# Layer 1 of a two-layer masked convolution: the differences of neighbouring rows on GpSimd instead of VectorE

**Profiler page.** One profiled execution on the slowest core, in us unless ns is written; L12 is line 12 of the kernel. 1 busy time (PEld: TensorE's weight loads), 2 busy tenths in 40 slices (PEclk: granted clock), 3 DMA queues, 4 the chain that ended last, 5 costly groups with the idle time before them and its releaser, 6 DMA issues.

```text
span 407.2 us, 6255 instructions; the slowest of 8 cores (403.6 to 407.2 us)
## 1 busy us (share of the span) xinstructions
PE 379.9 (93%) x2332; PEld 247.3 (61%) x2332; DVE 282.7 (69%) x612; ACT 210.5 (52%) x268; POOL 69.0 (17%) x182
## 2 busy tenths in 40 slices
PE   4999999999954999999999999999999989899994
PEld 2895757777732655556555655555566656675684
DVE  2167788457598798999888447244999987853443
ACT  2341945877820776898577741215546653422222
POOL 1220411102000017221433002130000100010123
PEclk9988999999995999999999999999999998999999
DMA  7999999999934997617396000559999995333333
GB/s 214 312 314 317 319 324 322 344 337 325 343 125 72 289 173 174 163 60 233 76 269 172 1 2 0 188 117 206 222 209 200 208 270 184 137 124 150 142 130 105
DMA packets 15806, 80.16 MB, mean 197 GB/s; under 512 B 1952, under 2 KB 4384, under 8 KB 15008
## 3 DMA queue, kind: packets, MB, share of 16 engines
q1 hardware_dynamic: 15776, 79.77, 68.6%
HBM read 61.94 MB, written 34.59 MB: 237 GB/s over the span
## 4 chain that ended last, share of the span: by engine, by line
PE 56%; DMA 18%; DVE 12%; SPq 7%; ACT 3%; issue 3%; POOL 0%; POOLq 0%; DVEq 0%; ACTq 0%
PE psum L1130 39%; DMA big<-xu 18%; PE psum L1266 13%; SPq L558 6%; DVE bn L856 4%; PE psum L1317 2%; PE psum L1287 1%; DVE big L996 1%; DVE store L1101 1%; SPq L567 1%; DVE big L1093 1%; DVE big L1094 1%; ACT big L798 1%; DVE store L996 1%; ACT store L749 0%
## 5 line engine op out<-in xcount | busy, mean ns | idle before, releaser
L1130 PE MATMUL psum<-store,wparts 128*128 128x376 f16 (+21 forms) x804 | 130.2, 320 | 0.0
L1130 PE MATMUL psum<-store,bands 128*128 128x384 f32 (+23 forms) x384 | 118.0, 456 | 4.3 <-POOL store L625 4.3
L1130 PEld LDWEIGHTS psum<-store,wparts 128*128 128x128 f16 x804 | 76.5, 97 | 50.8
L1130 PEld LDWEIGHTS psum<-store,bands 128*128 128x128 f32 x384 | 72.2, 201 | 37.7 <-issue 14.0
L1266 PE MATMUL psum<-store,wparts 128*128 128x336 f16 (+26 forms) x618 | 62.9, 255 | 5.3 <-DVE big L1094 3.8
L798 ACT ACTIVATE big<-psum,sc 128x352 f32<-128x352 f32 (+14 forms) x29 | 20.8, 718 | 73.5 <-PE psum L1266 38.2
L1266 PEld LDWEIGHTS psum<-store,wparts 128*128 128x128 f16 x618 | 43.2, 98 | 20.5 <-issue 6.2
L856 DVE BATCH_NORM_STATS2 bn<-store 128x6 f32<-128x512 f32 (+4 forms) x88 | 43.4, 563 | 14.1 <-POOL store L625 14.1
L856 DVE BATCH_NORM_STATS2 bn<-big 128x6 f32<-128x512 f32 (+1 forms) x48 | 29.5, 680 | 27.7 <-DMA big<-xu 27.6
L718 ACT ACTIVATE store<-store,sc 128x128 f32<-128x128 f32 (+15 forms) x32 | 37.2, 1195 | 13.9 <-DMA store<-xl 13.7
L697 ACT ACTIVATE store<-psum 128x128 f32<-128x128 f32 (+10 forms) x22 | 17.6, 803 | 35.9 <-PE psum L1130 29.2
(11 more groups left out here) (211 smaller groups left out, 407.3 us busy)
## 6 DMA issues: line engine op xcount, KB each, us to landing
big<-xu SPq DMA_DIRECT2D x16, 1023.5 KB, 25.6
out_u<-xu SPq DMA_DIRECT2D x16, 1023.5 KB, 18.2
store<-xl SPq DMA_DIRECT2D x2, 1032.0 KB, 12.5
store<-xl SPq DMA_DIRECT2D x2, 968.0 KB, 26.4
out_l<-big SPq DMA_DIRECT2D x2, 960.0 KB, 10.4
store<-xl SPq DMA_DIRECT2D x2, 904.0 KB, 26.5
store<-xl SPq DMA_DIRECT2D x2, 840.0 KB, 29.1
out_l<-big SPq DMA_DIRECT2D x2, 832.0 KB, 16.7
```

The lines of the kernel that those rows point to most:

```text
L1130: ins = T.matmul(out[:, t:t + cnt, o:o + width], wt, src[:, :, p0:p0 + width], start=b not in seen, stop=last_of[b] == n)
```

**Starting point.**

| what | value |
|---|---|
| median of 3 runs | 408.32 us (408.16 to 409.25) |
| profiled execution | 409.02 us, span 407.2 us |
| TensorE busy | 379.9 us (93%) |
| VectorE busy | 282.7 us (69%) |
| ScalarE busy | 210.5 us (52%) |
| GpSimd busy | 69.0 us (17%) |
| chain that ended last | TensorE 56%, DMA 18%, VectorE 12% |

**Reference program.**

```python
# x: (1, 16, 2048, 2048) f32; one 6 x 11 filter per channel and layer
def conv(x, weight):
    m = tril(ones(2048, 2048))
    y = conv_general_dilated(where(m, x, 0), weight[:, None], (1, 1),
                             ((5, 0), (5, 5)), feature_group_count=16)
    return where(m, y, 0)

def gn(v):   # 8 groups of two channels: a core holds one whole group
    return (v - mean(v)) / sqrt(var(v) + 1e-5)   # over the group

x = x + conv(gn(x), w0)     # layer 0
x = x + conv(gn(x), w1)     # layer 1
```

**Modification.** The three instructions that form the differences of one chunk move from VectorE's queue to GpSimd's. On VectorE they stood behind a slot's copies and low parts, for the next slot's two chunks. On GpSimd the first two chunks are done before the correction of step 0, once the sums of layer 1 are ready, and the others behind the correction of each step. The waits on the low parts of chunk k - 2 and the signal to ScalarE stay the same.

```diff
@@ gpsimd
+            def differences(k):
+                v, e = raw_of(*SPLITS[k]), e_stage(k)
+                if k >= 2:
+                    pool.wait_ge(s_flo, k - 1)
+                G.tensor_tensor(e[:, :, 1:], odds(v)[:, :, :-1], evens(v)[:, :, 1:], ALU.subtract)
+                link(G.tensor_scalar(e[:, :, 0:1], evens(v)[:, :, 0:1], -1.0, None, ALU.mult))
+                G.tensor_tensor(odds(v), odds(v), evens(v), ALU.subtract).then_inc(s_diff, 1)
+
+            def stage_differences(s):
+                for k in splits_after(s):
+                    differences(k)
+
+            pool.wait_ge(s_sums1, 1)
+            stage_differences(SPLIT_SLOT0)
             pool.wait_ge(s_fix1, 1)
             for s, (ch, q) in enumerate(STEPS1):
...
                 if q < FE:
                     v = diagonal(*out_at(s), q, first, last)
                     G.tensor_tensor(v, v, fix1[:, ch, 0:4].unsqueeze(1).broadcast_to([P, last - first, 4]), ALU.add).then_inc(s_fixed, 1)
+                    if s >= SPLIT_SLOT0:
+                        stage_differences(s + 1)
                     continue
...
                 ins.then_inc(s_fixed, 1)
+                stage_differences(s + 1)
@@ vector
-            def differences(k):
-                v, e = raw_of(*SPLITS[k]), e_stage(k)
-                if k >= 2:
-                    dve.wait_ge(s_flo, k - 1)
-                V.tensor_tensor(e[:, :, 1:], odds(v)[:, :, :-1], evens(v)[:, :, 1:], ALU.subtract)
-                link(V.tensor_scalar(e[:, :, 0:1], evens(v)[:, :, 0:1], -1.0, None, ALU.mult))
-                V.tensor_tensor(odds(v), odds(v), evens(v), ALU.subtract).then_inc(s_diff, 1)
...
-                for k in splits_after(s + 1):
-                    differences(k)
```

**Estimate beforehand.** The prediction took TensorE to bound the kernel, with VectorE just as full where the change acts. It took 3.6 us of idle time and 0.8 us of clock from 408.3: 403.9, say 404.0 us, 402.2 to 408.0 in 8 cases of 10.

**After the run.** The edit saved 0.92% of the run time.

The changed kernel takes 404.96 us (404.65 to 405.12) beside 408.62 us for the kernel before, both medians of 4 runs: ratio 0.9908, 95% interval 0.9891 to 0.9926, which is 3.0 to 4.5 us.

The account below looks back on a forecast made before the run.

Parts of the forecast that it names:

- Where TensorE waits, and for what: From 330 to 350 us TensorE idles 3.6 us, waiting for VectorE's copies out of PSUM queued behind splits and differences.
- VectorE's 9.9 us in ten become 6 to 7: Where the change acts, VectorE's busy time falls from 9.9 us in ten to some 6 to 7.
- all 23.5 us of moved work: Differences taken off VectorE in the stretch where the change acts: 11.9 + 5.8 + 5.8 = 23.5 us.
- The 3.6 us of idle time go: From 330 to 350 us the copies out of PSUM come in time and TensorE's 3.6 us idle vanish.
- What the lower clock cost, at most 1.7 us, of which half: From 330 to 350 us TensorE's clock of 0.90 and 0.93 cost at most 1.0 + 0.7 us; half counted, 0.8.
- The total: Whole kernel: 408.3 - 3.6 - 0.8 = 403.9, say 404.0 us.
- What follows 360 us moves forward whole: After 360 us TensorE is busy with its own work, which moves forward whole.
- GpSimd in time: Two largest pairs of a step take GpSimd about 6.5 us against TensorE's 8, so ScalarE and VectorE aren't held up.
- The price per number: GpSimd's differences: 1.9 ns more per number, from additions of 128 in 423 ns and 512 in 1152 ns.
- The feared pace of 4.9 ns per number: GpSimd beside busy VectorE: first pairs 13.8 us a step, five steps lose 16 us, end about 413 us; slower 0.17.

**Why the prediction was right in direction and in size, and which of its terms were off.**

**The main cause.** In one place two chunks' differences stood in VectorE's queue ahead of the copy out of PSUM that TensorE waited for. They took 1.7 us there and made TensorE wait 2.28 us instead of 0.90. A second wait of the same kind cost 1.08 us more. On five of the eight cores, the slowest among them, the first wait was followed by a fall of TensorE's granted clock to 0.50, the lower of its two levels (1.2 GHz), so that the next 48 products took 7.21 instead of 5.58 us. On the other three cores the same wait was followed by no fall; from the end of the first wait to the end of the last such wait before 355 us they took 11.9 us and the five cores 13.6 us, and all eight take 10.9 us after the change. Moving the differences of the last eight chunks alone gave 404.72 us, the whole gain (404.96 us with all 22 moved, 408.62 before); moving the fourteen larger ones alone gave 408.44 us, nothing; moving only the two chunks ahead of the first wait gave 405.50 us. In each of the kernels that shortened the first wait to 0.9 us or less the clock stayed at 1.00 on all eight cores.

**Where TensorE waits, and for what: right.** The prediction put the loss at 330 to 350 us, at copies out of PSUM queued on VectorE behind splits (of a chunk into high and low f16 parts; VectorE makes the low ones) and differences.

**"VectorE's 9.9 us in ten become 6 to 7": wrong in size for most of the stretch, and beside the point.** They became 8.70, 9.06 and 6.90 us in the three stretches from 300 to 330, since the low parts became slower: 1351 instead of 876 ns for 640 numbers. It costs nothing there. From 260 to 329 us TensorE didn't wait in either kernel, and with VectorE still at 9.93 of 10 us the full gain came. The prediction counted all 23.5 us of moved work as relief; only the differences of the last eight chunks were of use. A full engine is not a late one: until 329 us VectorE ended its work in time for the next result, as a step of 54 products took TensorE some 7.8 us there (200 products in the 29 us from 300). Behind that, a step's 48 products take 5.6 us.

**"The 3.6 us of idle time go": too large.** Of the two waits, 2.28 and 1.57 us with the part behind 350 us, 0.90 and 0.50 us stay, so 2.45 us went. Behind the differences the prediction named the splits, but its sum left them nothing to cost: the low parts of two chunks stand ahead of the same copies, and they stayed. With no differences on any engine TensorE still waited 0.55 + 0.36 = 0.91 us; the other 0.49 us are the low parts slowed by GpSimd.

**"What the lower clock cost, at most 1.7 us, of which half": too small for the slowest core.** There it was 1.63 us, nearly all of it: the shorter wait wasn't followed by a fall at all. On the three cores without a fall it was nothing. Which cores it falls on isn't explained by any run.

**The total: near by luck.** The two errors nearly cancelled: 3.6 + 0.8 = 4.4 us were predicted. The traces of the two slowest cores show 2.5 us at the two waits and 1.63 us of clock, 4.1 in all, and the times 3.7 us, with 3.0 to 4.5 in the interval.

**What follows 360 us moves forward whole: right.** From the end of the second wait to the end of the span it takes 57.0 us before and after. TensorE isn't busy in every microsecond there, as the prediction read it: from 395 us on it waits three more times, 1.5 us in all, and as long after the change.

**GpSimd in time: right for TensorE.** It took 1358 ns for 704 numbers where 1.5 us were predicted, 5.9 us for the two largest chunks where 6.5 were, and up to 1890 ns for 632 numbers beside VectorE. The price per number came from two rows that aren't alike: the 128 numbers in 423 ns were f32 multiplied by a mask, not an addition, and the 512 in 1152 ns f16 added. That it came so near is luck as well. ScalarE, which wasn't to be held up, waited for differences, 3.1 us in six waits from 291 to 318 us, where TensorE had no gap. The feared pace of 4.9 ns per number, 13.8 us for the two largest chunks, didn't come: the two chunks of 640 numbers took GpSimd 7.3 us, from 284.81 to 292.14, beside a busy VectorE, under a step's 8 us.

**What to carry to other kernels.**

Before moving work off a full engine, find the instruction on which the bottleneck waits, and list what stands ahead of it in its engine's queue: that stretch, here 1.7 us in one place and 1.1 in another, bounds what a move can take off the waits themselves, and not the sum of what is moved. Price a wait of TensorE together with the work behind it, and on every core: here 1.4 us more waiting brought 1.6 us of slower products with it on five cores of eight, and the time is that of the slowest. Moving as little as does the job (eight small chunks instead of 22) gave the same time here, 404.72 beside 404.96 us, and left VectorE's low parts from 280 to 330 us at 778 ns on average, where moving all made them 1106.

**What the runs showed of the hardware.**

VectorE and GpSimd slow each other, but not in every instruction. The low parts of the even and odd rows, which read two tiles from SBUF, went from 876 to 1351 ns for 640 numbers beside GpSimd and back to 879 without its subtractions, while the copies out of PSUM, which read one tile from SBUF and one from PSUM, kept their 584 ns for 352 numbers, although GpSimd formed differences beside some of them. The Trainium skill, in "SBUF — State Buffer", section "Who interferes with whom", states that a VectorE instruction with two SBUF inputs contends with a GpSimd instruction that reads SBUF, that one with at most one SBUF input doesn't outside VectorE's two-port modes, and that the order of issue decides which of two contending instructions blocks. These rows agree. So does the other direction: GpSimd's negation of 8 numbers took 239 ns on average in one staging buffer's chunks, and 581 ns in the other's, which fall beside VectorE's low parts. The order shows in the low parts of the differences, which read two tiles from SBUF too and kept 872 to 873 ns for 640 numbers (877 before): a subtraction of 576 numbers that GpSimd started 0.27 us after one of them took 1.61 us, and the next of that size, started just ahead of VectorE's instruction, 1.15 us.

TensorE's clock stayed at 1.00 after waits of 0.36 to 0.91 us and of 1.57 us. Behind the wait of 2.3 us it fell to 0.50 on five of eight cores before the change, and on three of eight with the fourteen larger chunks moved; on the others it stayed at 1.00 behind the same wait. On the slowest core it didn't fall at once: the products resumed at 336.67 us, and the clock was 0.98 from 337 to 338 and 0.50 from 338 to 341. The Trainium skill, in "TensorE: Matmul & The Clock Gate", Part 1, "What's actually happening", tells of a gate with two levels that is set by how busy the engine has been recently; the rows, with 0.50 and 1.00, agree on the two levels.
